# Expert tiles of one list each against tiles of which four are made of two half-width lists

## The edit

The lists are no longer cut in tiles of 512 alone. Thirteen tiles (`FULL`) take 512 rows of one list. Nine halves of 256 rows (`HALVES`) take the rest; two of them side by side make a tile of 512 columns, at every fourth place (tiles 3, 7, 11 and 15, counted from 0), and the last half is tile 17 by itself. So there are 18 tiles, 17 of 512 columns and one of 256. In a tile of two halves, each half has its own list, first row, weights and experts:

- POOL copies two sets of up matrices for each item, the second set into `two`, a buffer that lies where the kernel kept rows that are dead by then. In these tiles and in the last one the down matrices are copied by ACT instead, each item's copies in two parts, one ahead of `ahi` and one behind it; ACT reads the lists' numbers into registers at the tile's first item.
- PE's up is done half by half: 24 matmuls of 128x256 in place of 12 of 128x512, each half waiting for its own copy. Down keeps its 12 matmuls of 128x256.
- SP issues two loads of rows, two stores of turned weights and eight spread loads for such a tile. All other work keeps its width of 512, but for tile 17, where everything is half as wide and only two sends are left.
- `tile_table` on DVE gets longer (three counts become two rounds of them), and POOL writes three more small constants during attention.

Cut to its core:

```diff
-NTILES = (T * TG + NG * (BW - 1)) // BW
+HW = BW // 2
+FULL = -(-(T * TG - NG * (BW - 1)) // BW)
+HALVES = (T * TG + NG * (HW - 1)) // HW - 2 * FULL
+SLOTS = FULL + HALVES
+PERIOD = 4
+NTILES = FULL + (HALVES + 1) // 2
+def parts_of(r):
+
+    if r == NTILES - 1:
+        return [(SLOTS - 1, 0, HW)]
+    turn, place = divmod(r, PERIOD)
+    if place == PERIOD - 1:
+        return [(FULL + 2 * turn + i, HW * i, HW) for i in range(2)]
+    return [(r - turn, 0, BW)]
...
+    downs_by_act = [r for r in range(NTILES) if len(PARTS_OF[r]) > 1 or r == NTILES - 1]
+    def columns(q):
+        kind, x = jobs[q]
+        return BW if kind == "S" else WIDTH[x]
...
+        n_up, n_down = (4 * w for w in (2 * NS * I, D))
+        wups = [wup, t["two"][:, 0:n_up].rearrange("p (a b n) -> p a b n", a=2, b=2)]
+        wdns = [wdn, t["two"][:, n_up:n_up + n_down].rearrange("p (a b n) -> p a b n", a=2, b=2)]
...
-                    row = sp.value_load(t["tile_row"][0:1, r:r + 1], min_val=0, max_val=NG * T)
-                    sp.dma_start(xs[:, :, :], d["lists"][bass.ds(row, BW), :].rearrange("(i p) c -> p i c", p=P)
-                                 ).then_inc(s_xs, 16)
+                    for slot, c0, w in PARTS_OF[r]:
+                        row = sp.value_load(t["tile_row"][0:1, slot:slot + 1], min_val=0, max_val=NG * T)
+                        sp.dma_start(xs[:, c0 // P:(c0 + w) // P, :],
+                                     d["lists"][bass.ds(row, w), :].rearrange("(i p) c -> p i c", p=P)
+                                     ).then_inc(s_xs, 16)
...
-                    sp.dma_start(d["cwt"][E * r:E * r + E, :], zw[:, :]).then_inc(s_cws, 16)
+                    for slot, c0, w in PARTS_OF[r]:
+                        sp.dma_start(d["cwt"][E * slot:E * slot + E, 0:w], zw[:, c0:c0 + w]).then_inc(s_cws, 16)
...
+                        for row, (slot, c0, w) in zip(rows, PARTS_OF[r]):
+                            src = d["cwt"][k:E * SLOTS - EPG + k + 1, 0:w][bass.ds(row, 1), :]
+                            sp.dma_start(cwb[:, k, c0:c0 + w], src.broadcast_to([P, w])).then_inc(s_cwb[k], 16)
...
-                    unit = units[m // EPG]
-                    for part in range(2):
-                        pool.tensor_copy(wup[:, m % 2, part, :],
-                                         W[:, SHARED + m % EPG:U - EPG + m % EPG + 1, part, :][
-                                             :, bass.ds(unit, 1), 0:2 * NS * I].rearrange(
-                                             "p a n -> p (a n)")).then_inc(s_wu, 1)
+                    if m // EPG == PERIOD - 1:
+                        need("sent", t["s_sent"], all_sent)
+                        for b in own:
+                            need(f"out{b}", s_out[b], 16)
+                    for room, unit in zip(wups, units[m // EPG]):
+                        for part in range(2):
+                            pool.tensor_copy(room[:, m % 2, part, :],
+                                             W[:, SHARED + m % EPG:U - EPG + m % EPG + 1, part, :][
+                                                 :, bass.ds(unit, 1), 0:2 * NS * I].rearrange(
+                                                 "p a n -> p (a n)")).then_inc(s_wu, 1)
...
                 def copy_down(m):
+                    if m // EPG in downs_by_act:
+                        return
...
-                    if r and k == EPG - 1:
+                    if r and k == EPG - 1 - (r == NTILES - 1):
...
+                    for n, (unit, first, width) in enumerate(some):
+                        if jobs[q][0] == "R":
+                            done = EPG * (PARTS_UPTO[x] - len(some)) + k * len(some) + n + 1
+                            need("wu", s_wu, 2 * done)
+                        parts, at = (unit[:, 0, :], unit[:, 1, :]), slice(first, first + width)
+                        for gate, bank in ((0, hg[it % 2]), (1, hu[it % 2])):
+                            m = 0
+                            for half in range(NS):
+                                c0 = (gate * NS + half) * I
+                                for w, h in ((parts[0], hhi), (parts[0], hlo), (parts[1], hhi)):
+                                    ins = pe.matmul(bank[:, at], w[:, c0:c0 + I], h[:, q % 2, half, at],
+                                                    start=(m == 0 and n == 0), stop=(m == 5),
+                                                    skip_group_check=len(some) > 1)
+                                    m += 1
                     ins.then_inc(s_u, 1)
...
+                        if x in downs_by_act:
+                            done = EPG * sum(len(PARTS_OF[r]) for r in downs_by_act if r < x) + (k + 1) * len(PARTS_OF[x])
+                            need("wdt", s_wdt, 2 * done)
+                        else:
+                            need("wd", s_wd, 2 * (EPG * sum(r not in downs_by_act for r in range(x)) + k + 1))
...
+                        some = [W[:, k, :, 2 * NS * I:WU]]
+                    for i in range(columns(q) // P):
+                        unit = some[i * len(some) // TPB]
+                        parts = unit[:, 0, :], unit[:, 1, :]
...
+                chosen = []
+
+                def copy_down(it, part):
+                    m, x = tile_items.index(it), jobs[items[it][0]][1]
+                    if m == EPG * (PERIOD - 1):
+                        need("sent", t["s_sent"], all_sent)
+                        for b in own:
+                            need(f"out{b}", s_out[b], 16)
+                    need("d", s_d, tile_items[m - 2] + 1)
+                    if m % EPG == 0 and part == 0:
+                        need("table", s_table, 1)
+                        chosen[:] = [act.value_load(t["tile_unit"][0:1, slot:slot + 1], min_val=0, max_val=E - EPG)
+                                     for slot, c0, w in PARTS_OF[x]]
+                    for room, unit in zip(wdns, chosen):
+                        act.activation(room[:, m % 2, part, :],
+                                       W[:, SHARED + m % EPG:U - EPG + m % EPG + 1, part, :][
+                                           :, bass.ds(unit, 1), 2 * NS * I:WU].rearrange("p a n -> p (a n)"),
+                                       ACT.Copy).then_inc(s_wdt, 1)
...
                     silu(it)
+                    two = jobs[q][0] == "R" and jobs[q][1] in downs_by_act
+                    if two:
+                        copy_down(it, 0)
                     act_high(it)
+                    if two:
+                        copy_down(it, 1)
```

More of the change, by code:

```diff
@@ L1139, in routing_space @@
              ("gtmp", QT * NG), ("place", QT * NG), ("top", QT * 8), ("wsum", QT), ("both", QT), ("later", QT),
[L1140 to L1141 removed]
+             ("carry", 4 * NG), ("bias", E), ("steps8", NB), ("upto4", NG * NG), ("slot_no", SLOTS),
+             ("slot_16", SLOTS), ("slot_row", SLOTS), ("taken", NG + 1), ("cum", NG), ("granules", NG), ("more", NG),
+             ("step", 2 * NG), ("rest", NG), ("first", 1), ("row_f", SLOTS))
     r, at = {}, 0
@@ L1448, in tile_table @@
-    yield dve.tensor_tensor(past, r["tile_no"].unsqueeze(2).broadcast_to([P, NTILES, NG]),
-                            cum.unsqueeze(1).broadcast_to([P, NTILES, NG]), ALU.is_ge)
+    over, upto, past, taken, cum, granules = (r[k] for k in ("over", "upto", "past", "taken", "cum", "granules"))
+    steps, more, rest = r["steps8"].unsqueeze(1).broadcast_to([P, NG, NB]), r["more"], r["rest"]
+    count, kept = r["carry"][:, 3, :], taken[:, 0:NG]
+    f, h = slice(0, FULL), slice(FULL, SLOTS)
+    cums = [cum, granules]
@@ new lines, in tile_table @@
+    step = [r["step"][:, NG * i:NG * i + NG] for i in range(2)]
+    yield dve.tensor_tensor(over, count.unsqueeze(2).broadcast_to([P, NG, NB]), steps, ALU.is_ge)
+    dve.tensor_scalar(rest, count, float(TG), float(BW), ALU.mult, ALU.add)
+    yield dve.tensor_reduce(more, over, AX_X, ALU.add)
+    yield dve.tensor_tensor(upto, r["upto4"], more.unsqueeze(1).broadcast_to([P, NG, NG]), ALU.mult)
+    yield dve.tensor_reduce(cum, upto, AX_X, ALU.add)
+    yield dve.tensor_scalar(cum, cum, float(FULL), None, ALU.min)
@@ new lines, in tile_table @@
+    dve.tensor_copy(taken[:, 0:1], cum[:, 0:1])
+    yield dve.tensor_tensor(taken[:, 1:NG], cum[:, 1:NG], cum[:, 0:NG - 1], ALU.subtract)
+    dve.tensor_scalar(step[0], kept, float(-BW), float(T), ALU.mult, ALU.add)
+    dve.tensor_tensor(step[1], taken[:, 1:NG + 1], kept, ALU.subtract)
+    dve.tensor_scalar(r["first"], taken[:, 0:1], float(BW), None, ALU.mult)
+    yield dve.scalar_tensor_tensor(out=rest, in0=kept, scalar=float(-2 * BW), in1=rest, op0=ALU.mult, op1=ALU.add)
+    dve.tensor_scalar(step[1], step[1], float(BW), float(T), ALU.mult, ALU.add)
@@ new lines, in tile_table @@
+    yield dve.tensor_tensor(over, rest.unsqueeze(2).broadcast_to([P, NG, NB]), steps, ALU.is_gt)
+    yield dve.tensor_reduce(more, over, AX_X, ALU.add)
```

(19 more changed lines are left out.)

140 lines of the change are left out of this document (70 added, 70 removed).

## The program it belongs to

```python
logits = xf @ gate_w.T
scores = jax.nn.sigmoid(logits)
sfc = scores + gate_bias
grp = sfc.reshape(n, NG, epg)                    # 16 experts in 4 groups of 4
g_scores = jax.lax.top_k(grp, 2)[0].sum(-1)
_, gidx = jax.lax.top_k(g_scores, TG)            # each row keeps 2 groups
...
hg = jnp.einsum('nh,eih->nei', xf, Wg)
hu = jnp.einsum('nh,eih->nei', xf, Wu)
act = jax.nn.silu(hg) * hu
y = jnp.einsum('nei,ne,ehi->nh', act, cw, Wd)
shared = jax.nn.silu(xf @ Ws_g.T) * (xf @ Ws_u.T) @ Ws_d.T
y = y + shared
return (x + y.reshape(b, s, h)).astype(hidden_states.dtype)
```

## The kernel as it stood

| | us |
|---|---|
| median of three runs | 2142.78 (2141.27 to 2144.37) |
| the profiled execution | 2135.55 |
| its span in the trace | 2133.80 |
| stage R: first transposes of tile 0 to PE's last matmul | 1763.4 to 2118.8 |
| GpSimd's last four sends and what follows them | 2122.2 to 2133.8 |
| PE busy over the span | 2036.8 (95%) |

### Profiler output for the unedited kernel

One profiled execution on the slowest core, in us unless ns is written; L12 is line 12 of the kernel. 1 busy time (PEld: TensorE's weight loads), 2 busy tenths in 40 slices (PEclk: granted clock), 3 DMA queues, 4 the chain that ended last, 5 costly groups with the idle time before them and its releaser, 6 DMA issues. The chain is left out here.

```text
span 2133.8 us, 44373 instructions
## 1 busy us (share of the span) xinstructions
PE 2036.8 (95%) x17927; PEld 1090.0 (51%) x17927; DVE 1684.6 (79%) x2173; ACT 1405.7 (66%) x2742; POOL 647.3 (30%) x867
## 2 busy tenths in 40 slices
PE   7999999999999999999999999999999898999996
PEld 5543333444444444344444433444444787888886
DVE  7788888999999878899999988777777764555554
ACT  5356677788888878678888888677766333444442
POOL 2011111110111111111111120303346573878777
PEclk9999999999999999999999999999999899999998
DMA  6542311123411211431211131000012644555552
GB/s 217 156 76 58 63 38 36 44 70 62 94 47 47 63 47 43 84 76 37 70 49 50 64 116 58 18 17 21 21 37 69 260 163 129 123 118 121 115 121 46
DMA packets 123695, 167.72 MB, mean 79 GB/s; under 512 B 17457, under 2 KB 95794, under 8 KB 122722
## 3 DMA queue, kind: packets, MB, share of 16 engines
q1 hardware_dynamic: 109328, 147.40, 24.4%
q0 software_dynamic: 14016, 17.45, 4.6%
q10 hardware_dynamic: 146, 0.03, 0.0%
HBM read 89.96 MB, written 76.03 MB: 78 GB/s over the span
## 5 line engine op out<-in xcount | busy, mean ns | idle before, releaser
L1023 DVE TENSOR_REDUCE mx<-S 128x2 f32<-128x1024 f32 (+3 forms) x1152 | 1277.6, 1134 | 162.3 <-PE S L890 114.1
L993 ACT ACTIVATE prob<-ST 128x512 f32<-128x512 f32 (+3 forms) x2304 | 1168.1, 559 | 333.3 <-PE ST L911 251.8
L937 PE MATMUL O<-prob,V 128*17 128x256 f32 (+1 forms) x8704 | 670.5, 380 | 1.0 <-POOL prob L858 1.0
L890 PE MATMUL S<-K,Q 48*128 48x512 f32 (+3 forms) x2304 | 552.6, 476 | 22.2 <-DVE mx L1023 19.4
L911 PE MATMUL ST<-Q,K 49*128 49x512 f32 (+3 forms) x2304 | 477.8, 411 | 27.8 <-ACT prob L993 22.7
L890 PEld LDWEIGHTS S<-K,Q 48*128 48x128 f32 x2304 | 215.1, 183 | 443.3 <-issue 280.3
L858 POOL TENSOR_SCALAR_AFFINE_SELECT prob<-prob 128x512 f32<-128x512 f32 x128 | 81.8, 639 | 873.1 <-ACT prob L993 873.1
L937 PEld LDWEIGHTS O<-prob,V 128*17 128x17 f32 x8704 | 144.6, 95 | 289.9 <-issue 279.3
L911 PEld LDWEIGHTS ST<-Q,K 49*128 49x128 f32 x2304 | 217.6, 185 | 111.3 <-ACT prob L993 89.5
L1765 PE MATMUL gate_up<-hhi,wup 128*128 128x512 f32 x608 | 204.6, 397 | 0.0
L1888 ACT ACTIVATE sg<-gate_up 128x512 f32<-128x512 f32 x92 | 55.1, 599 | 161.5 <-PE gate_up L1765 161.4
(11 more groups left out here) (244 smaller groups left out, 1626.5 us busy)
## 6 DMA issues: line engine op xcount, KB each, us to landing
late<-cwt SPq DMA_DIRECT2D x76, 256.0 KB, 3.9
lists<-wbd SPq DMA_DIRECT2D x132, 138.0 KB, 2.3
parts<-wcut SPq DMA_DIRECT2D x108, 128.0 KB, 2.1
units<-parts SPq DMA_DIRECT2D x18, 768.0 KB, 12.4
Q<-qs SPq DMA_DIRECT2D x192, 64.0 KB, 2.4
xs<-lists SPq DMA_DIRECT2D x19, 552.0 KB, 3.8
K<-ks SPq DMA_DIRECT2D x18, 512.0 KB, 9.3
wraw<-in_wcat SPq DMA_DIRECT2D x54, 128.0 KB, 2.2
```

The lines of the kernel that those rows point to most:

```text
L890: ins = pe.matmul(out[:, ab, 0:w], Q[g, n % QR, p, r * P:(r + 1) * P], K[G % 2][g, p, c * BW:c * BW + w], start=True, stop=not diag)
L937: ins = pe.matmul(O[32 * a:32 * a + VC, c0:c1], V[:, G, k, VC * a:VC * (a + 1)], prob[:, s % NP, a, c0:c1], start=s in FIRST and h == 0, s ...
L993: act.activation(prob[:, s % NP, 2 * p + ab, c0:BW], ST[i % ST_BANKS][:, c0:BW], ACT.Exp).then_inc(s_exp, 1)
L1023: dve.tensor_reduce(mx[:, n % 2, a:a + step + 1:step, c], S[slot % S_RING][:, :, 0:w], AX_X, ALU.max).then_inc(s_free, 1)
```

## Measured

Run time went down by 0.68%.

The changed kernel took 2134.39 us (median of 5, 2128.60 to 2134.82); the kernel before, run beside it, 2144.37 us. The ratio of the timed runs is 0.9932, with a 95% interval of 0.9910 to 0.9955: 14.6 us less, of which the interval leaves 9.6 to 19.3. It is not the quotient of these two medians, which is 0.9953 (10.0 us less) and lies at the edge of the interval; the repeat in experiment 2, with more timed runs on both sides, has 0.9934 by the ratio and 0.9933 by the medians. The prediction, 2117 of 2142.78, was a ratio of 0.9880, or 26 us. So the sign was right, and nearly half of the gain is missing. The ratio, carried to 2142.78, gives 2128.2 us, inside the range of 2109 to 2130 and near its upper end; the new median by itself, 2134.39, is above it.

What follows compares the result with a forecast made beforehand. PE bound the kernel, busy for all 18.06 us of a full tile's round; POOL's last sends came second. -18.06 (fewer tiles) + 1.8 (PE) - 9.7 (end) = -26.0 us, from 2142.78 to 2117 us; range 2109 to 2130.

Steps and rivals of the forecast that it cites:

- Fewer tiles: Stage of the lists: 18 tiles run instead of 19, so one full round less, -18.06 us.
- PE in a tile of two halves: Ups as 24 narrow matmuls take 2.86 us against 2.75: 0.44 us a tile, +1.8 us for the four tiles.
- The estimate from the spacing of isolated matmuls: PE's ups by N/2.4 + 2.5 ns: 2.62 us narrow against 2.59 wide, 0.5 us lost over four tiles; not taken.
- POOL, zero: Tiles of two halves: POOL's extra up copies end before PE needs them, smallest margin 0.34 us, so no cost.
- ACT, zero: Tiles of two halves: ACT's four copies per item and two register loads cost PE nothing; margin at `hlo` 0.4 us.
- The first rival, ACT late: ACT holds PE up at each tile of two halves, 1.15 us a tile, 4.6 us in all: 2121 us; chance 0.16.
- POOL late for PE: POOL's slower pairs make PE wait, 6 us over four tiles and 1.4 at the end: 2124 us; chance 0.12.
- The spill: ACT's copies overrun their slack in all 16 items; at 1.05 us a copy slower than before, 2149 us; chance 0.04.
- these late cases: The rivals with ACT late (2121 us, chance 0.16) and POOL late (2124 us, chance 0.12).
- SP, table and constants, zero: SP's extra loads and stores, DVE's longer table and POOL's three constants cost nothing; without the table's cover about 3 us.
- The end: From the third up of the last tile but one to the span's end: 30.7 us instead of 40.40, -9.7 us.

Runs made afterwards that it cites:

- experiment 2: The changed kernel, unedited, timed and profiled a second time: ratio 0.9934 to the kernel before, stage of the lists 353.00 us.
- experiment 3: The changed kernel with DVE's `tokens` step (row numbers to whole numbers) as a reduction, not a copy: ratio 0.9875 to the kernel before, 2123.40 us.
- experiment 4: The changed kernel with ACT's register loads moved behind the last item of the tile before: ratio 0.9919 to the kernel before, stage 350.86 us.
- experiments 1 and 2: The kernel before and the changed kernel, both unedited, run and profiled again: ratios 1.0007 and 0.9934 to the kernel before, stages 369.02 and 353.00 us.
- experiment 9: The kernel before with 18 tiles of 512 rows instead of 19, nothing else: ratio 0.9921 to the kernel before, stage 353.85 us.

## Afterwards

### Why the prediction was right in sign and too large in size

*Fewer tiles, -18.06 us: right.* The full round is 18.07, and a tile less in the kernel before saves 15.3 us, 18.06 less the 2.5 that real rows at the end take back, within 0.3.

*PE in a tile of two halves, +1.8 us for four: too high.* The first up of tile 11, its second half and the down behind it start at

```profile
1992.99 0.28 PE L1843 MATMUL gate_up<-hhi,wup 128*128 128x256 f32 x1
...
1994.43 0.28 PE L1843 MATMUL gate_up<-hhi,two 128*128 128x256 f32 x1
...
1995.79 0.28 PE L1874 MATMUL ya<-wdn,ahi 128*128 128x256 f32 x1
```

so 24 narrow matmuls took 2.80 us (120 ns apart with `wup`, 113 with `two`), not 2.86. Two rounds of 18.13 against 18.065 make 0.13 for a tile, 0.5 for four. The estimate from the spacing of isolated matmuls that the Trainium skill gives ("TensorE: Matmul & The Clock Gate", section "Back-to-back issue gap") was 0.5; it was the better one, since it took both widths from one formula, where I took one of them from down's row.

*POOL, zero: right for PE, and here the argument failed.* PE waits for copies once, 1.9 us in the last tile, where 2 were forecast. But the step reads "POOL costs nothing as long as its copies keep their pace", and it looked only at when PE needs them. The very run of copies that keeps the pace holds DVE, for which the prediction had no term in these tiles: its step of four elements was put at nothing without being named. Cost: 1.65 us in three tiles (19.79 against 18.14 in experiment 3) and 2.22 in the first (20.39 against 18.17), 7.2 us in all.

*ACT, zero: right, but for the first tile.* The parts came as worked out: the copies took 0.40 us, a register load 0.29 (median), and the loads of tile 11 were done 1.06 us behind the silu's start (1995.99), as the chain of waits shows:

```profile
L1998 ACTq TENSOR_LOAD <-row_space x9: 272/285/469, 1847.6 to 2106.0; - x9
```

```profile
1996.30 0.15 ACTq L1998
...
1997.03 0.02 ACTq L1998
```

`hhi` began 3.92 us behind the silu's start, 0.92 later than in a full tile. `hlo` was done at 2001.83, and PE needed it for the turned weights:

```profile
2002.31 0.60 PE L1817 MATMUL tpe<-identf,xs 128*16 128x128 f32 x4
```

That is a margin of 0.48 where 0.4 was forecast. In the first tile of two halves one register load took 0.47 us and both were done only 1.59 us behind the silu's start (1848.92 less 1847.33); there PE waited 1.95 us for `alo` and not 1.39, and 1.39 with the loads out of the way (experiment 4). The prediction's sentence that all of ACT's rows of 512 columns or fewer lie at 0.63 us or below was misread (ACT has 16 operations of 128x512, `big<-tp,mod`, of 0.78 us on average), but nothing came to hang on it.

What the step followed was `hlo` to the turned weights, and no further along DVE: `tokens` and the second item's product, `ahi` and `alo` stand behind it. The first rival, ACT late (4.6 us), had a like sign and place and a wrong cause: with the loads out of the way the wait stays at 1.39 us in all four tiles (experiment 4). POOL late for PE (7.4 us) had nearly the size of the stall, but PE waited for POOL in no tile of two halves. The spill did not occur. The range reached to 2130 to take in these late cases, and neither is what took the time; that the time by the ratio, 2128.2 us, lies inside is luck.

*SP, table and constants, zero: right* within the 2.5 us that experiments 1 and 2 leave.

*The end, -9.7 us: too much, it was -6.4.* From the copy set off by the third up of the last tile but one to the span's end it is 34.05 us where 30.7 was forecast and 40.4 stood before:

```profile
2099.05 1.18 POOL L1708 CAST wup<-units 128x512 fp32r x2 [2.26 <-PE gate_up L1843]
...
2119.12 1.54 POOL L1732 DMA_INDIRECT out<-yo,late  x1 [0.30 <-issue]
2123.78 1.54 POOL L1732 DMA_INDIRECT out<-yo,late  x1 [3.12 <-DMA out<-yo,late]
2125.62 1.54 POOL L1732 DMA_INDIRECT out<-yo,late  x1 [0.30 <-issue]
```

The fourth send of tile 16 came at 20.1 (forecast 19.4), the first of tile 17 at 4.66 behind it (3.47), the end at 7.48 behind the last (6.05). The last two numbers, 3.47 and 6.05, were read from tiles whose rows are dropped; experiment 9 shows what real rows make of them. They are 2.6 of the 3.3 us that are missing here, the later fourth send is the rest.

With the sizes measured the sum is -18.1 + 0.5 + 7.2 - 6.4 = -16.8 us, against 16 to 17 in the stage. Without the stall it is -24.0, and experiment 3 has 24.6. The forecast of 26 lacked the stall (7.2) and had the end 3.3 us too short, against 1.3 too much for PE.

### What to carry to other kernels

When work is piled up on GpSimd, look at what VectorE does beside it: a four-element step of no account can wait for a whole run of copies, and everything queued behind it waits too. A step whose time already varies with its neighbours (0.16 or 0.39 us) may be competing for something; ask what it costs if the neighbour doesn't pause. And before a duration is carried over from the end of a program, see whether the transfers there moved anything.

### What was not expected of the hardware

- A VectorE copy of 128x4, or a two-input operation on the same data, beside an unbroken run of GpSimd copies of 128x512, 0.56 us apart, ends when the last of them has just started: 2.27 us (2.28 for the two-input operation) where that start was 2.2 us off, 1.17 us for the copy where it was 1.1 off, 0.16 in a pause. A reduction takes 0.15 beside the same run. Why the step took 0.16 us in three tiles of the kernel before, at the start of a narrow copy with copies on either side, is open.
- The scattered sends of 128 rows let the next tile go 1.1 us earlier where their rows are dropped (3.47 against 4.55 to 4.66 us), and the program's end follows the last send 1.4 us earlier.
- In the second profile of the changed kernel PE's wait of 1.95 us in the first tile of two halves was followed by a stretch at the lower level of the clock (1.2 GHz). The window has a granted clock of 0.92 and lasted 21.96 us, where the first profile, with the same wait and the higher level throughout, has 20.39. First the second profile, then the first:

```profile
1866.57:1888.53 21.96, 20.01 (x147) 19.15 (x145) 12.04 (x16) 12.01 (x29) 17.13 (x20) 0.92 0.57 116
```

```profile
1848.57:1868.96 20.39, 18.44 (x146) 17.58 (x145) 12.05 (x16) 12.01 (x29) 17.13 (x20) 1.00 0.56 119
```
